# Selective-scan and Hadamard-MLP kernel: prologue order, weight loading and norm scales rearranged

**Profiler page.** The page is one execution under the profiler, slowest core; times in us unless marked ns, Lnnn a source line. Parts: engine busy times, 40 slices in busy tenths (PEclk is TensorE's granted clock), DMA queues, the critical chain, the costliest instruction groups (busy, mean ns, idle before and its releaser), DMA issues.

```text
span 1195.4 us, 12998 instructions
## 1 busy us (share of the span) xinstructions
PE 1069.9 (90%) x3848; PEld 539.2 (45%) x3848; DVE 1021.0 (85%) x1161; ACT 603.6 (50%) x1092; POOL 925.3 (77%) x564
## 2 busy tenths in 40 slices
PE   2577679999999999999998999899998989997988
PEld 1222124545544464446444554546453554445535
DVE  3379889999999989999999999999999999995322
ACT  3645366555654455555754555646654554443120
POOL 0479999878998889887998899878998898774000
PEclk9676559999999999999999999999999999899989
DMA  5898877765767676776768676867667576540000
GB/s 216 192 251 190 191 170 159 163 154 128 193 154 164 136 174 156 171 162 142 182 140 177 139 180 138 185 137 173 168 144 163 122 178 151 130 89 18 1 1 18
DMA packets 99493, 176.38 MB, mean 148 GB/s; under 512 B 12960, under 2 KB 21600, under 8 KB 98784
## 3 DMA queue, kind: packets, MB, share of 16 engines
q1 hardware_dynamic: 98272, 171.36, 62.9%
q0 software_dynamic: 1152, 4.19, 1.0%
HBM read 150.34 MB, written 8.39 MB: 133 GB/s over the span
## 4 chain that ended last, share of the span: by engine, by line
PE 56%; POOL 13%; DVE 10%; issue 10%; ACT 5%; DMA 3%; SPq 1%; DVEq 0%; POOLq 0%; ACTq 0%
PE p_r L444 17%; PE p_r L433 13%; POOL h_s L939 8%; PE p_r L439 8%; PE p_dt L388 7%; PE p_y L399 6%; DVE h_s L752 5%; PE p_r L450 3%; POOL bt_s L919 3%; DVE bt_s L737 2%; DMA bt_s<-dx_rows 2%; ACT p_dt L526 2%; ACT tok L543 1%; PE p_r L423 1%; ACT tok L541 1%
## 5 line engine op out<-in xcount | busy, mean ns | idle before, releaser
L939 POOL TENSOR_TENSOR h_s<-h_s,c_s 128x1024 f32<-128x1024 f32 x256 | 604.2, 2361 | 86.8 <-DVE h_s L752 76.6
L526 ACT ACTIVATE p_dt<-p_dt,an_s 128x512 f32<-128x512 f32 x512 | 331.3, 658 | 327.5 <-PE p_dt L388 327.1
L388 PE MATMUL p_dt<-kdt,pick_s 128*128 128x512 f32 x512 | 327.8, 665 | 47.3 <-DVE h_s L752 46.9
L752 DVE TENSOR_TENSOR_SCAN h_s<-p_dt,carry,bt_s 128x512 f32<-128x512 f32 x256 | 321.2, 1272 | 8.2 <-ACT p_dt L526 5.8
L752 DVE TENSOR_TENSOR_SCAN h_s<-p_dt,bt_s 128x512 f32<-128x512 f32 x256 | 305.1, 1212 | 26.0 <-ACT p_dt L526 15.8
L444 PE MATMUL p_r<-nT,w_s 128*128 128x512 f32 x512 | 243.9, 605 | 3.2 <-ACT nT L677 3.1
L919 POOL TENSOR_TENSOR bt_s<-bt_s,b_s 128x1024 f32<-128x1024 f32 x96 | 227.1, 2366 | 13.8 <-DMA bt_s<-dx_rows 13.7
L737 DVE TENSOR_TENSOR bt_s<-bt_s,p_b 128x1024 f32<-128x1024 f32 x160 | 192.5, 1203 | 5.1 <-DMA bt_s<-dx_rows 5.1
L388 PEld LDWEIGHTS p_dt<-kdt,pick_s 128*128 128x128 f32 x512 | 100.4, 202 | 204.5 <-DVE h_s L752 128.7
L433 PE MATMUL p_r<-nT,gu_s 128*128 128x512 f32 x352 | 169.4, 605 | 2.7 <-ACT nT L672 2.7
L399 PE MATMUL p_y<-h_s,ysel_s 128*32 128x512 f32 x1024 | 148.0, 652 | 16.6 <-POOL h_s L939 16.6
(11 more groups left out here) (86 smaller groups left out, 734.5 us busy)
## 6 DMA issues: line engine op xcount, KB each, us to landing
bt_s<-dx_rows SPq DMA_DIRECT2D x512, 256.0 KB, 5.3
kdt<-st_dt SPq DMA_DIRECT2D x64, 128.0 KB, 5.3
tok<-in_x SPq DMA_DIRECT2D x8, 512.0 KB, 7.1
xr_s<-xb_s SPq DMA_DIRECT2D x64, 64.0 KB, 3.9
dx_rows<-dx_s SPq DMA_DIRECT2D x16, 256.0 KB, 5.1
b_s<-xb_s SPq DMA_DIRECT2D x64, 64.0 KB, 4.9
xo<-in_x SPq DMA_DIRECT2D x8, 512.0 KB, 7.1
out<-res POOLq DMA_DIRECT2D x8, 512.0 KB, 5.5
```

The lines of the kernel that those rows point to most:

```text
L388: nc.tensor.matmul(p_dt[DT_BANK[u]][:, :], sel, kdt[:, h, p // 16, :], start=True, stop=True)\
L526: A(p_dt[DT_BANK[u]][:, :], p_dt[DT_BANK[u]][:, :], ACT.Exp, scale=an_s[:, c:c + 1]).then_inc(a_dA, 1)
L752: V.tensor_tensor_scan(h_s[:, u % 8, :], p_dt[DT_BANK[u]][:, :], bt_s[:, u % 16, :], carry[:, u:u + 1] if par else 0.0, ALU.mult, ALU.add) ...
L939: G.tensor_tensor(h_s[:, two, :], h_s[:, two, :], c_s[:, h, :].unsqueeze(1).broadcast_to([P, 2, T]), ALU.mult)\
```

**Timings so far.**

| what | value |
|---|---|
| median of 3 runs | 1200.27 us (1199.26 to 1200.33) |
| the profiled execution's own time | 1197.15 us |
| its span | 1195.4 us |
| granted TensorE clock, mean | 0.943 of full |

**Reference program.**

```python
# x: (4, 1024, 256) float32
x = x + attn(layernorm(x))            # "attn" is a Mamba block followed by an MLP
x = x + ffn(layernorm(x))

def attn(h0):
    zxbcdt = rmsnorm(h0, n1) @ in_proj.T          # split: z 256, x 64, B 64, C 256, dt_raw 128
    dt = softplus(dt_raw @ dt_proj.T + dt_b)
    # x and B are repeated 4 times over the groups; A = -exp(A_log), 32 states per channel
    h = exp(dt * A) * h + (dt * x) * B            # step by step along the 1024 positions
    y = sum over states of (h * C) + x * D_param
    h = h0 + (y * silu(z)) @ out_proj.T
    xn = rmsnorm(h, n2)
    return h + (silu(xn @ gate.T) * (xn @ up.T)) @ down.T

def ffn(x):                                       # 256 -> 1024 -> 256
    return fwht(silu(x @ W1.T) * (x @ W3.T)) @ W2.T     # fwht: Walsh-Hadamard transform over 1024
```

**Modification.** SyncE issues x and the identity first; the five small loads (`a_log`, norm weights, `dt_b`, `d_par`) are issued by ScalarE. In the prologue only the first half of the states is carried through to the store of dt * x; the second half's dt is finished in slots 0 to 2 of tile 0, and SyncE's prologue is one written sequence. `n1` and `n2` scale the copies of the transposed activations instead of `in_s` and `gu_s`; the 0.5 of `out_s` and `down_s` moves into two VectorE products. `out_s`, `gu_s`, `down_s`, `w1_s`, `w3_s` are loaded in tiles 0 and 1, and the Hadamard transform of W2 on TensorE is in slots 15 to 23 of tile 0. In tile 0 ScalarE, not GpSimd, copies the carries. The next x is taken up at slot 38 of the prologue rather than 59.

```diff
+START_X_SLOT = 38
+W2_SLOT = 15
@@ block.sync
-            sp.dma_start(par_s[:, 0:2], n1).then_inc(l_w["a"], 16)
-            ...
-            sp.dma_start(in_s[:, :, :, :], in_w).then_inc(l_w["b"], 16)
-            ...
             sp.dma_start(tok[:, :, :], rows(x_t, 0)).then_inc(l_x, 16)
+            sp.dma_start(ident_s[:, :], ident).then_inc(l_w["ident"], 16)
+            sp.dma_start(in_s[:, :, :, :], in_w).then_inc(l_w["in"], 16)
+            sp.dma_start(dtw_s[:, :, :], dt_w).then_inc(l_w["dtw"], 16)
+            sp.dma_start(had_s, had).then_inc(l_w["had"], 16)
+            sp.dma_start(hd_s[:, 0:4, :]..., w2).then_inc(l_w["had"], 16)
+            sp.dma_start(bt_s[:, 0:4, :]..., pick).then_inc(l_w["pick"], 16)
+            sp.dma_start(ysel_s[:, :], ysel).then_inc(l_w["ysel"], 16)
+            def start():
+                sp.wait_ge(mm["uT"], 2)
+                sp.dma_start(tok[:, :, :], rows(x_t, 1)).then_inc(l_x, 16)
+                sp.wait_ge(a_xb, 1)
+                load_xr(0, 0, 0)
+                load_b(0, 0)
+                keep_rows(0, 0, 0)
+                load_run(0, 0, 0)
+                load_dt(0, 0)
+                load_run(0, 0, 1)
+                load_xr(0, 0, 1)
+                load_b(0, 1)
+                load_run(0, 0, 2)
+            def load_weights(i, u):
+                if i == 0 and u == 44:
+                    sp.dma_start(out_s[:, :, :], out_w).then_inc(l_w["out"], 16)
+                if i == 0 and u in (48, 56):
+                    k = (u - 48) // 8
+                    sp.dma_start(gu_s[:, k, :, :], gu_w[:, k, :, :]).then_inc(l_w["gu"], 16)
+                if i == 1 and u == 2:
+                    sp.dma_start(down_s[:, 0:GB, :], down_w[:, 0:GB, :]).then_inc(l_w["down"], 16)
+                    sp.dma_start(down_s[0:64, GB, :], down_w[0:64, GB, :]).then_inc(l_w["down"], 16)
+                if i == 1 and u in (10, 18):
+                    k = (u - 10) // 8
+                    sp.dma_start(w1_s[:, k, :], w1[:, k, :]).then_inc(l_w["w13"], 16)
+                    sp.dma_start(w3_s[:, k, :], w3[:, k, :]).then_inc(l_w["w13"], 16)
             def body(i, par, pre, units, post):
                 if known(i) and i == -1:
-                    (loads of had, w2, out_w, gu_w, down_w)
+                    start()
+                    return
-                if known(i) and i == 0:
-                    sp.dma_start(w1_s[:, :, :], w1).then_inc(l_w["f"], 16)
-                    sp.dma_start(w3_s[:, :, :], w3).then_inc(l_w["f"], 16)
                 for u in range(U):
+                    if known(i):
+                        load_weights(i, u)
+                    if known(i) and i == 0 and u == 2:
+                        keep_rows(0, 0, 1)
+                        load_dt(0, 1)
@@ block.scalar
-            for k in range(KD):
-                A(in_s[:, k, :, :], in_s[:, k, :, :], ACT.Copy, scale=par_s[:, k:k + 1]).then_inc(w_in, 1)
-            def scale_weights(): ...
+            def keep_carry(k):
+                act.wait_ge(v_sc, 2 * k + 2)
+                two = slice(2 * k % 8, 2 * k % 8 + 2)
+                A(carry[:, 2 * k:2 * k + 2], h_s[:, two, T - 1], ACT.Copy).then_inc(a_car, 1)
+                    if known(i) and i == 0 and u == 0:
+                        keep_dt(0, 1)
+                    if known(i) and i == 0 and u % 2 == 0 and u >= 2:
+                        keep_carry(u // 2 - 1)
-                                A(uT_s[:, other, k, :], ring[BANK["uT", k]][:, :], ACT.Copy).then_inc(a_uT, 1)
+                                A(uT_s[:, other, k, :], ring[BANK["uT", k]][:, :], ACT.Copy,
+                                  scale=par_s[:, k:k + 1]).then_inc(a_uT, 1)
@@ block.vector (gate_z; the product for hd_s in the MLP alike)
-                V.tensor_tensor(zs_s[:, h, :], p_y[:, :], zs_s[:, h, :], ALU.mult).then_inc(v_yz, 1)
+                V.scalar_tensor_tensor(out=zs_s[:, h, :], in0=zs_s[:, h, :], scalar=0.5, in1=p_y[:, :], op0=ALU.mult,
+                                       op1=ALU.mult).then_inc(v_yz, 1)
@@ block.gpsimd
-                        if par == 0:
+                        if known(i) and i == 0:
+                            pool.wait_ge(a_car, k + 1)
+                        elif par == 0:
```

More of the change, by code:

```diff
@@ L159, in build @@
         ring = [bank(f"p_r{k}") for k in range(RING)]
-        l_w = {w: sem(f"l_{w}") for w in ("a", "b", "c", "d", "e", "f")}
-        l_x, l_xo, l_xrep, l_out = sem("l_x"), sem("l_xo"), sem("l_xrep"), sem("l_out")
+        l_w = {w: sem(f"lw_{w}") for w in ("an", "par", "in", "ident", "dtw", "pick", "ysel", "had", "out", "gu", "down",
+                                          "w13")}
+        l_x, l_xo, l_out = sem("l_x"), sem("l_xo"), sem("l_out")
+        l_xrep = [sem(f"l_xrep{h}") for h in range(2)]
         l_rows = sem("l_rows")
@@ L167, in build @@
         l_b = [sem(f"l_b{h}") for h in range(2)]
-        w_in, w_gu, w_out, w_an, w_zero, w_pick, w_had, w_w2, w_w2c = (
-            sem(f"w_{n}") for n in ("in", "gu", "out", "an", "zero", "pick", "had", "w2", "w2c"))
+        w_an, w_zero, w_pick, w_had, w_w2, w_w2c = (
+            sem(f"w_{n}") for n in ("an", "zero", "pick", "had", "w2", "w2c"))
         pe_dt, pe_y = sem("pe_dt"), sem("pe_y")
@@ L188, in build @@
         v_fa, v_hd, v_o = sem("v_fa"), sem("v_hd"), sem("v_o")
-        g_rr, g_rr2, g_car, g_bt = sem("g_rr"), sem("g_rr2"), sem("g_car"), sem("g_bt")
+        g_rr, g_rr2, g_car, g_bt, a_car = (sem(n) for n in ("g_rr", "g_rr2", "g_car", "g_bt", "a_car"))
         g_hc, g_r, g_r2, g_r3, g_dx, g_hx = (sem(f"g_{n}") for n in ("hc", "r", "r2", "r3", "dx", "hx"))
@@ L217, in known, with x_slot @@
             return isinstance(i, int)
+        def x_slot(i):
+            return START_X_SLOT if known(i) and i == -1 else X_SLOT
         def from_tile(i, least):
@@ L292, in load_b, with load_xr @@
                       .then_inc(l_b[h], 16)
+            def load_xr(t, par, h):
+                for g in range(GH):
+                    sp.dma_start(xr_s[g:P:GH, par, h, :], xb_s[NS * h:NS * h + NS, :]).then_inc(l_xrep[h], 16)
+            def start():
[24 more added lines that the diff above has]
+                    sp.dma_start(w3_s[:, k, :], w3[:, k, :]).then_inc(l_w["w13"], 16)
             def body(i, par, pre, units, post):
@@ L318, in body @@
                             for h in range(2):
-                                for g in range(GH):
-                                    sp.dma_start(xr_s[g:P:GH, 1 - par, h, :], xb_s[NS * h:NS * h + NS, :])\
-                                      .then_inc(l_xrep, 16)
+                                load_xr(nt, 1 - par, h)
                         if u == ENDS["dtp0", 0] + 6:
@@ L453, in dense, with transform_w2, weights_there @@
                     ins.then_inc(mm[stage[:3] if stage[:3] == "dtp" else stage], 1)
[L455 to L462, removed]
+            def transform_w2(k):
+                if k == 0:
+                    pe.wait_ge(w_had, 6)
+                    for stage, n, t in (("uT", 1, 1), ("xb", 0, 1), ("dtr", 0, 1), ("z", 1, 0), ("c1", 0, 0)):
+                        done(stage, n, t)
+                if k >= RING:
+                    pe.wait_ge(w_w2c, k - RING + 1)
+                nc.tensor.matmul(ring[k % RING][:, :], had_s, hd_s[:, 4 + k, :], start=True, stop=True)\
+                    .then_inc(w_w2, 1)
+            def weights_there(i, u):
+                if i == 0 and u in range(W2_SLOT, W2_SLOT + 8, 2):
+                    transform_w2((u - W2_SLOT) // 2)
+                if i == 0 and u == W2_SLOT + 9:
+                    pe.wait_ge(w_w2c, 4)
+                if i == 1 and u == 0:
+                    pe.wait_ge(l_w["out"], 16)
+                if i == 1 and u == ENDS["hT", 1]:
+                    pe.wait_ge(l_w["gu"], 32)
+                if i == 1 and u == ENDS["gate", GB]:
+                    pe.wait_ge(l_w["down"], 32)
+                if i == 1 and u == ENDS["xT", 0]:
+                    pe.wait_ge(l_w["w13"], 64)
             def body(i, par, pre, units, post):
@@ L468, in body @@
                 for u in range(U):
[L469 to L476, removed]
+                    if known(i):
+                        weights_there(i, u)
+                    if known(i) and i == -1 and u == ENDS["xb", 0]:
+                        pe.wait_ge(l_w["in"], 16)
+                    if known(i) and i == -1 and u == ENDS["dtp0", 0]:
+                        pe.wait_ge(l_w["dtw"], 16)
+                    if known(i) and i == -1 and u == U - 2:
+                        pe.wait_ge(w_pick, 1)
+                        pe.wait_ge(l_w["ysel"], 16)
                     if (units if u + 2 < U else pre):
@@ L485, in body @@
                             dense(q, j, i, par, on)
-            pe.wait_ge(w_pick, 1)
-            pe.wait_ge(w_in, 2)
-            pe.wait_ge(l_w["c"], 80)
+            pe.wait_ge(l_w["ident"], 16)
             bodies(pe, body)
@@ L494, in _ @@
```

(133 more changed lines are left out.)

18 lines of the change are left out of this document (3 added, 15 removed).

**Predicted.** The prediction took TensorE to set the pace from tile 2 on, so only the first scan and tile 0 could win time: 16 + 8 = 24 us, giving 1176 us, range 1163 to 1189.

**After the run.** New time over old: 0.9857, so faster.

| what | before | after |
|---|---|---|
| median | 1200.30 us (1199.26 to 1201.45, 4 runs) | 1182.90 us (1182.44 to 1184.15, 4 runs) |
| the profiled execution's own time | 1197.15 us | 1184.15 us |
| its span | 1195.4 us | 1182.3 us |
| granted TensorE clock, mean | 0.943 | 0.954 |

The ratio of the times is 0.9857 (95% interval 0.9839 to 0.9874): 17.4 us less by the medians. The two profiled executions differ by 13.1 us only, because the one of before ran 3.1 us under its median and the one of after 1.25 us over its own. Times are therefore compared by medians, and the traces are used for where in the span a difference arises. One execution in the experiments, the profiled one of the kernel with the later wait, was granted a clock of 0.646 and took 1577.72 us; it is left out of the times, and only its first 40 us are read.

A forecast was written before the change was run, and what follows sets the result against it.

The forecast's parts named there:

- The gain was to reach the end undiminished: From tile 2 on: TensorE sets the pace, busy 714.54 of 750 us, so the gain ahead of it arrives whole.
- x issued first: Chain before the first scan: x, issued first and alone, lands near 4.5 us instead of 13.3, about 9 us earlier.
- From xb to the first scan: Copy of xb to first scan pass: 26 us falls to about 19 with half the states and the run issued sooner.
- The first scan was to start 16 us earlier: Start of the first scan: near 35 us instead of 51.2, 16 us earlier.
- The 18.66 us wait behind the load of W1 and W3: Tile 0: an 18.66 us wait for a run, behind the load of W1 and W3, goes.
- GpSimd was to limit tile 0 afterwards: Tile 0: GpSimd is the limit, at 2.36 us for the product and about 0.4 for the carry with its gap.
- taking 32 carries from it: Tile 0: 32 carries taken from GpSimd free up to 12 us, but VectorE is close behind.
- 8 us were forecast for tile 0: Tile 0, 117 us long before: the change was counted to win 8 us in it.
- The norm scales were to ride on copies that exist already: From tile 2 on: norm scales ride on existing copies, so the change hardly touches that stretch; no size given.
- The slower way: Tiles 0 and 1: dense weights delay the scan's runs, two 15 us waits, near 1206 us; slower by over 0.2%: 0.06.
- The predicted 24 us: Whole kernel: 16 us from the first scan plus 8 us from tile 0, giving 1176 us.

**Why the kernel got faster, and where the prediction missed.**

The kernel takes 17.4 us less because tile 1 starts earlier, by 13.9 us in the traces; everything after that runs at the old pace. The main cause is the order of the loads: weights out of the way of x and of the scan's first runs (a run is the load of dt * x for four units). With W1 and W3 loaded at the start of tile 0 again the changed kernel took 7.2 us more, and with x issued last of SyncE's loads 5.9 us more. With SyncE's prologue in the old order it took 3.6 us more by the medians and 5.5 by the ratios to the kernel before, and with the carries on GpSimd 1.6 us more, which is within the uncertainty. These numbers are not shares of the gain: x issued last landed 1.6 us later than in the kernel before, and parts need not add up. What it is worth alone to leave the second half of the states and the scaling of weights out of the prologue, and to load the other weights later, was not measured.

Point by point:

- **The gain was to reach the end undiminished, since TensorE sets the pace later on.** It did: from the first scan of tile 1 to the end 1025.1 us before and 1025.9 after, and a start 3.2 us earlier still, made by moving one wait, took 3.35 us off the end. But the later stretch is not the same in every trace. With the carries on GpSimd and without the transform of W2 tile 1 started 1.7 and 3.2 us earlier than in the changed kernel, and tiles 1 and 2 gave 2.4 to 2.5 us back, with a fall of the granted clock in each of these tiles.
- **x issued first was to make the chain about 9 us earlier.** This step was mis-sized. x landed at 4.85 us instead of 13.3, as forecast, but the transposes of x started only 5.6 us earlier (15.09 against 20.66 us) and the copy of x and B (`xb`) 4.6 us earlier (20.77 against 25.35). ScalarE waited until 10.25 us for four loads of 1 KB that nothing in that step reads. They landed 4.7 to 7.5 us after their issue beside SyncE's weights; in the kernel before, issued first, the same loads took 1.8 us. With the wait put behind the statistics these steps went on at 6.78 us and the kernel took 1179.55 us. The last 1.0 us went to the four products between transposes and copy, 3.72 us instead of 2.73. The Trainium skill, DMA: Bandwidth & Descriptors, section Issuing engines are not separate DMA queues, says that loads issued by ScalarE, SyncE and GpSimd run on the same DMA engines and interleave; the 7.53 us of a 1 KB load on ScalarE's queue agrees.
- **From xb to the first scan 7 us less were forecast.** 20.1 us instead of 25.9, 5.8 us less. What ends last there has changed: no longer the first run, ready at 37.0 us, but the spread dt at 39.4. Putting SyncE's old order back moved the first scan by 1.6 us in one trace.
- **The first scan was to start 16 us earlier.** 10.3 us in the two traces, of which the two terms above account for all.
- **The 18.66 us wait behind the load of W1 and W3 was to go.** It went, but it was no wait of 18.66 us: that is the time from issue to landing, while the engines were at work for most of it. For runs after the first, GpSimd waited 5.6 us in tile 0 of the kernel before and VectorE 2.1. With these weights back in place tile 0 grew by 5.3 us in the trace and the kernel by 7.2 us.
- **GpSimd was to limit tile 0 afterwards, and taking 32 carries from it to free up to 12 us.** The size of this step failed, and the limit holds for half of the tile. A carry with its gap takes 0.22 us in the trace of the kernel before (82.98 to 83.20 us) and not 0.4, so 32 come to 7 us. In the second half of tile 0 GpSimd was the limit: busy for 56.4 of 57.6 us before, and the half took 55.3 us after the change and 57.6 with the carries back on GpSimd. In the first half GpSimd waited 6.9 us for ScalarE's copies of the carries, and the half took 60.2 us, as against 57.8 with the carries on GpSimd. So in these two traces the move won 2.3 us and lost 2.4, and tile 0 was as long either way (115.5 and 115.4 us). The loss is not fixed: two other kernels with ScalarE's copies, one with x issued last and one without the transform of W2, took 58.5 and 57.7 us for the first half.
- **8 us were forecast for tile 0.** 3.6 us in the traces. The landing gave 5.3 and the carries nothing in sum; where the remaining 2 us went is not shown. Without the transform of W2, which the change put into tile 0, the tile was 2.5 us shorter, but with x issued last, which changes nothing in the tile, it was 1.7 us shorter too. The kernel without the transform was not faster (1184.78 us).
- **The norm scales were to ride on copies that exist already.** They cost a little: the copy of uT went from 597 to 687 ns. The Trainium skill, ScalarE: Activation LUTs, section What ACT_TABLE_LOAD costs, puts about 93 ns on each operand that is a pointer to one value per partition; the 90 ns here agree. ScalarE is busy for half the span, and no loss in the later stretch shows. The products that took over the 0.5 kept their time (680 to 676 ns and 662 to 661 ns).
- **The slower way, weights in tiles 0 and 1 that delay the runs again,** did not come: over the whole span the engines waited for landings of bt_s twice, 10.9 us, both for the first run.

The predicted 24 us were thus 16 + 8 and came out as 10.3 + 3.6 in the traces and 17.4 in the timed runs. The traces show less because the profiled execution of before was 3.1 us faster than its median and that of after 1.25 us slower. The kernel with W1 and W3 in tile 0 also varied by 6.5 us from run to run, against 1.7 us for the changed one; that the stall's length varies is a likely reason, not one that was shown.

**What to carry to other kernels.**

A load that is issued first helps only as far as the next wait in program order: look for a wait on the same engine that collects several loads and stands ahead of the step, and move it to the first use of its data. Ahead of a kernel whose later pace is set by one engine, what counts is when the first unit starts, so keep weights that are needed later out of the queue of the first transfers. Before work is moved off an engine that is the limit, look when the engine that takes it over will get to it: in the second half of tile 0 the move of the carries won 2.3 us, and in the first half GpSimd waited for ScalarE and about as much was lost. A sum over the whole tile hides both.

**What the runs showed of the hardware.**

Loads of 1 KB, issued by ScalarE while SyncE had about 3.6 MB under way, took up to 7.53 us to land; issued by SyncE ahead of all other loads, in the kernel before, they took 1.8 us. Pieces of a run, 256 KB each, took 13.2 us in the median behind 2 MB of weights and 9.4 without. In tile 0 the granted clock was 0.71 on average (0.62 before), between its two levels of 1.2 and 2.4 GHz, with TensorE busy for 78.6 of 115.5 us and waiting in between; from tile 1 on it was 0.98. A fall to the lower level for 3.4 us in tile 2, in which TensorE is busy for 126 to 128 us, went with 132.5 to 132.6 us for the tile in three traces, as against 131.4 to 131.5 in four without it.
